# Row maxima sent from ScalarE's queue, weights' maxima amid the projections, weights scaled on ScalarE

## The edit

The row of maxima is sent from ScalarE's own queue, right behind the copy that makes it; SyncE only waits for it to order its loads. The weights are loaded twice: once early, into space that is free until the second buffer of maxima is used, where VectorE takes the absolute maxima between the pieces of the projections; and again later, for the scaling, which ScalarE does (steps 6 to 13), with the rounding constant added. VectorE then only subtracts and clips. ScalarE clears the second buffer of maxima in the place of a DMA. The variance of the second norm is spread over steps 11 and 12, ScalarE normalises its first two wide tiles, and each chunk's main queries are loaded in two halves, one row of maxima apart. GpSimd's clearing of pads comes ahead of the first norm.

```diff
+            for i in range(2):
+                for half in range(2):
+                    source = t[("w1", "w2")[i]].rearrange("(h k p) n -> h p k n", p=P, h=2)[half]
+                    sp.dma_start(raw[:, i, half, :].rearrange("p (k n) -> p k n", k=(1, FT // 2)[i]), source).then_inc(ld_raw[i][half], 16)
...
-            sp.dma_start(qk[0:KROWS, 1, 1, :, :].rearrange("r h t -> r (h t)"),
-                         qk[0:KROWS, 0, 1, :, :].rearrange("r h t -> r (h t)")).then_inc(ld_zero, 16)
...
-            def load_main_q(chunk, b):
+            def load_main_q(chunk, b, copy):
                 for row, heads, cols in shares():
-                    for r in (row, row + 2 * HD):
-                        sp.dma_start(qk[r:r + 2 * HD, b, 0, heads, :].rearrange("r h t -> r (h t)"),
-                                     chunk_of(0, chunk)[:, cols]).then_inc(ld_main[b], 16)
+                    r = row + 2 * HD * copy
+                    sp.dma_start(qk[r:r + 2 * HD, b, 0, heads, :].rearrange("r h t -> r (h t)"),
+                                 chunk_of(0, chunk)[:, cols]).then_inc(ld_main[b], 16)
...
-            def max_row(it, j):
-
+            def after_row(it, j):
                 sp.wait_ge(m_sb, 4 * it + j + 1)
-                sp.dma_start(max_row_of(j), mrow[:, j % 2, :]).then_inc(m_row[j % 2], 16)
...
                 if it:
-                    max_row(it, 0)
+                    after_row(it, 0)
+                    load_main_q(chunk, 0, 1)
                     load_v(p, 0)
...
                     load_main_k(chunk + 1, 1)
-                    load_main_q(chunk + 1, 1)
+                    load_main_q(chunk + 1, 1, 0)
                     extras(p + 1)
-                max_row(it, 2)
+                after_row(it, 2)
+                if it:
+                    load_main_q(chunk + 1, 1, 1)
...
+            pads(0)
+            pads(1)
+            pool.memset(xln_or_v[:, WT * DIM:], 0.0).then_inc(v_clear, 1)
             pool.wait_ge(consts_ok, 2)
             rstd1(0, 0, WT)
...
                 nc.scalar.activation(mrow[:, ph % 2, :], ps[0:HEADS, 7, DIM:DIM + P], ACT.Copy).then_inc(m_sb, 1)
+                act.wait_ge(m_sb, p + 1)
+                act.dma_start(max_row_of(ph), mrow[:, ph % 2, :]).then_inc(m_row[ph % 2], 16)
...
+                if n < 2:
+                    act.wait_ge(wm_ok[n], 1)
+                    clear_maxima(1, n)
                 high_part(n, 0)
...
+            def weight_scaled(i, q):
+
+                act.wait_ge(ld_w[i][q], 16)
...
+                part = (w1f, w2f)[i][:, q * WIDE:(q + 1) * WIDE]
+                nc.scalar.activation(part, part, ACT.Identity, scale=ISW[:, i:i + 1], bias=rnd[:, 0:1]).then_inc(ws_ok[i], 1)
+
+            def first_normalised(tile):
...
+                nc.scalar.activation(xq[:, tile % WT, :], x_sb[:, tile, :], ACT.Identity, scale=rs[:, tile:tile + 1],
+                                     bias=nmr[:, tile:tile + 1]).then_inc(xqa_ok, 1)
...
+                s = 4 * it + j
+                if 6 <= s < 14:
+                    weight_scaled((s - 6) // 4, (s - 6) % 4)
+                if s in (14, 15):
+                    for tile in range(2):
+                        first_normalised(2 * (s - 14) + tile)
...
+            weight_max(0, 0)
             dve.wait_ge(tab_sb, 8)
             for n in range(NWIDE):
                 products(n, 1)
                 if n == 0:
                     mean_over_deviation(1, WT, TILES)
                 v_low(n)
+                if n == 0:
+                    weight_max(0, 1)
+                    weight_max(1, 0)
+                if n == 1:
+                    weight_max(1, 1)
+                if n == 2:
+                    weight_row_max()
...
-                if 5 <= step < 9:
-                    weight_max(0, step - 5)
-                if step == 9:
-                    weight_scale(0)
-                if step in (10, 11):
-                    weight_scaled(0, step - 10)
-                if step in (12, 13):
-                    weight_rounded(0, step - 12)
-                if 11 <= step < 15:
-                    weight_max(1, step - 11)
-                if 10 <= step < 15:
-                    first_bias(step - 10)
-                if step == 14:
-                    variance(2, *PARTS2[0], TILES + PARTS2[0][1], var2_ok)
-                if step == 15:
-                    weight_scale(1)
+                if step == 1:
+                    scales()
+                if step in (2, 3, 4):
+                    biases(step - 2)
+                for i, steps in enumerate(((8, 10), (14, 15))):
+                    if step in steps:
+                        weight_rounded(i, steps.index(step))
+                if step == 11:
+                    variance_sums(2, *PARTS2[0], TILES + PARTS2[0][1])
+                if step == 12:
+                    variance_scaled(2, *PARTS2[0])
+                    variance_done(2, *PARTS2[0], var2_ok)
+                if step == 13:
+                    norm2_factors(0)
...
             last = TAIL - 1
+            quantised(0)
             normalise(last, 1)
             residual(last, 0)
             moments(last, 0)
-            norm2_factors(0)
-            norm2(0)
-            for half in range(2):
-                weight_scaled(1, half)
+            constant_row()
             normalise(last, 2)
             residual(last, 1)
             moments(last, 1)
-            for half in range(2):
-                weight_rounded(1, half)
-            second_bias()
+            quantised(1)
```

More of the change, by code:

```diff
@@ L164, in _build @@
     ld_ctx0, ld_wk, ld_wq = sem("ld_ctx0"), sem("ld_wk"), sem("ld_wq")
-    ld_pos, ld_ctx, ld_x0, ld_x, ld_wv, ld_misc, ld_wf = (
-        sem("ld_" + n) for n in ("pos", "ctx", "x0", "x", "wv", "misc", "wf"))
+    ld_pos, ld_ctx, ld_x0, ld_x, ld_wv, ld_misc = (
+        sem("ld_" + n) for n in ("pos", "ctx", "x0", "x", "wv", "misc"))
     ld_id = sem("ld_id")
@@ L181, in _build @@
     lo_ok = [sem("qlo_ok"), sem("klo_ok")]
-    scr_ok = [sem(f"scr{n}_ok") for n in range(NWIDE)]
+    keys_ok, queries_ok = ([sem(f"{w}{n}_ok") for n in range(NWIDE)] for w in ("keys", "queries"))
     zero_ok, zeros_ok, ld_zero = sem("zero_ok"), sem("zeros_ok"), sem("ld_zero")
@@ L196, in _build @@
     xb_ok, ld_bout = sem("xb_ok"), sem("ld_bout")
-    wm_ok, wm_ps, wma_ok, isw_ok = ([sem(f"{n}{i}") for i in (1, 2)] for n in ("wm_ok", "wm_ps", "wma_ok", "isw_ok"))
+    wm_ok = [sem(f"wm_ok{i}") for i in (1, 2)]
+    ld_raw = [[sem(f"ld_raw{i}_{half}") for half in range(2)] for i in (1, 2)]
+    ld_w = [[sem(f"ld_w{i}_{q}") for q in range(4)] for i in (1, 2)]
+    wm_ps, wma_ok, isw_ok, c12_ok, b2_ok = (sem(n) for n in ("wm_ps", "wma_ok", "isw_ok", "c12_ok", "b2_ok"))
     ws_ok, wu_ok = ([sem(f"{n}{i}") for i in (1, 2)] for n in ("ws_ok", "wu_ok"))
-    bu_ok, ld_w2 = sem("bu_ok"), sem("ld_w2")
+    bu_ok = sem("bu_ok")
     r2_ps, r2_ok, xc_ok = sem("r2_ps"), sem("r2_ok"), sem("xc_ok")
@@ L278, in store_keys @@
                 for i in range(2):
-                    sp.dma_start(rows[i], halves).then_inc(scr_ok[n], 16)
+                    sp.dma_start(rows[i], halves).then_inc(keys_ok[n], 16)
             def store_queries(n):
@@ L287, in store_queries @@
                     sp.dma_start(scr[0][2 * n + c].rearrange("(m x) (h t) -> (x h) m t", x=HD // 2, h=HEADS),
-                                 halves).then_inc(scr_ok[n], 16)
+                                 halves).then_inc(queries_ok[n], 16)
             def store_scratch(n):
@@ L340, in load_weights @@
                 if i:
-                    sp.dma_start(raw.rearrange("p (k n) -> p k n", k=2), source[:, 2 * q:2 * q + 2, :]).then_inc(ld_w2, 16)
+                    sp.dma_start(raw.rearrange("p (k n) -> p k n", k=2), source[:, 2 * q:2 * q + 2, :]).then_inc(ld_w[i][q], 16)
                 else:
-                    sp.dma_start(raw, source[:, q // 2, q % 2 * WIDE:(q % 2 + 1) * WIDE]).then_inc(ld_wf, 16)
+                    sp.dma_start(raw, source[:, q // 2, q % 2 * WIDE:(q % 2 + 1) * WIDE]).then_inc(ld_w[i][q], 16)
             def extras(p):
[L347 to L350, removed]
+                if p in (1, 2):
+                    store_keys(2, p - 1)
+                if p == 3:
                     store_queries(2)
[L352 to L356, removed]
+                if p in (6, 7):
+                    store_keys(3, p - 6)
+                if p == 8:
                     store_queries(3)
-                if 8 <= p < 12:
-                    load_weights(1, p - 8)
+                for i, steps in enumerate(((3, 4, 5, 5), (7, 8, 9, 10))):
+                    for q in range(4):
+                        if steps[q] == p:
+                            load_weights(i, q)
             def loads(it):
@@ L397, in _ @@
             load_main_k(0, 0)
-            load_main_q(0, 0)
+            for copy in range(2):
+                load_main_q(0, 0, copy)
             store_scratch(1)
+            sp.wait_ge(zeros_ok, 4)
```

(113 more changed lines are left out.)

91 lines of the change are left out of this document (33 added, 58 removed).

## What the kernel has to compute

```python
x = x + xattn(layernorm(x), ctx, pos, pos, Wq, Wkv, Wout, bout)   # q = x@Wq, k,v = ctx@Wkv, rope on q and k
x = x + ffn(layernorm(x), W1, b1, W2, b2, s1, s2)

# in ffn: 4-bit fake quantization; the scale of a weight needs the maximum over the whole weight
sw1 = max(abs(W1)) / 7;  W1_q = clip(round(W1 / sw1), -8, 7) * sw1
x_q = clip(round(x / s1), -8, 7) * s1
h   = x_q @ W1_q.T + b1_q;  h_q = clip(round(relu(h) / s2), 0, 15) * s2
sw2 = max(abs(W2)) / 7;  W2_q = clip(round(W2 / sw2), -8, 7) * sw2
out = h_q @ W2_q.T + b2_q
```

## Where the time went without the edit

| what | before |
| --- | --- |
| median of 3 runs | 236.73 us |
| profiled execution's own time / its span | 235.72 / 233.9 us |
| busy: PE, DVE, ACT, POOL | 177.0, 171.3, 146.5, 147.7 us |
| one exponential on ScalarE, 128x512 | 585 ns, 64 times |
| one absolute maximum of weights on VectorE, 128x512 | about 670 ns, 8 times |
| issue of one DMA on ScalarE's queue (three at the start) | 0.44, 0.64, 0.36 us |
| clearing half of an array of maxima on ScalarE, 128x2048 | 1.9 us, twice |
| low half on GpSimd, 128x512 | 1173 and 1158 ns, 32 times each |

### Profiler output for the unedited kernel

One profiled execution on the slowest core, in us unless ns is written; L12 is line 12 of the kernel. 1 busy time (PEld: TensorE's weight loads), 2 busy tenths in 40 slices (PEclk: granted clock), 3 DMA queues, 4 the chain that ended last, 5 costly groups with the idle time before them and its releaser, 6 DMA issues.

```text
span 233.9 us, 5540 instructions
## 1 busy us (share of the span) xinstructions
PE 177.0 (76%) x2082; PEld 118.9 (51%) x2082; DVE 171.3 (73%) x351; ACT 146.5 (63%) x247; POOL 147.7 (63%) x138
## 2 busy tenths in 40 slices
PE   0496999983376999959987977756864868759984
PEld 0262366542175766637665655544544445536663
DVE  2667589889544588854879799997499783779542
ACT  6767565941375788846778467772664564747850
POOL 0399799997356788875588487872596304764100
PEclk9996799999555599995999799996785897979999
DMA  6999994899998887899967679371000000011213
GB/s 135 312 340 222 227 256 146 161 192 273 193 137 234 211 181 199 190 241 213 239 166 181 136 194 188 80 144 34 1 4 0 1 3 0 0 45 48 90 45 135
DMA packets 32541, 33.88 MB, mean 145 GB/s; under 512 B 6412, under 2 KB 29092, under 8 KB 32292
## 3 DMA queue, kind: packets, MB, share of 16 engines
q1 hardware_dynamic: 32192, 33.33, 61.1%
q10 hardware_dynamic: 324, 0.22, 0.4%
HBM read 18.99 MB, written 8.39 MB: 117 GB/s over the span
## 4 chain that ended last, share of the span: by engine, by line
PE 31%; DVE 22%; POOL 19%; issue 13%; ACT 6%; DMA 4%; SPq 2%; ACTq 0%; POOLq 0%; DVEq 0%
PE ps L1213 6%; POOL prod_or_out L499 6%; POOL proj_or_probs L499 5%; POOL rot_or_w L459 5%; PE ps L1302 5%; PE ps L1190 4%; PE ps L1290 4%; DVE trig_or_ffn L975 4%; DVE nmax L873 3%; PE ps L1167 3%; PE ps L1094 3%; DVE prod_or_out L843 3%; DMA proj_w_or_b<-in_wk 2%; DMA qk<-mrow 2%; PE ps L1114 2%
## 5 line engine op out<-in xcount | busy, mean ns | idle before, releaser
L628 ACT ACTIVATE ctx_or_p<-ps 128x512 f32<-128x512 f32 x64 | 37.5, 585 | 34.9 <-PE ps L1167 34.9
L873 DVE TENSOR_REDUCE nmax<-ps 128x8 f32<-128x512 f32 x64 | 42.3, 687 | 16.1 <-PE ps L1114 15.3
L499 POOL TENSOR_TENSOR prod_or_out<-ctx_or_p,prod_or_out 128x512 f16<-128x512 f32 x32 | 37.1, 1173 | 21.8 <-ACT prod_or_out L640 21.8
L499 POOL TENSOR_TENSOR proj_or_probs<-ctx_or_p,proj_or_probs 128x512 f16<-128x512 f32 x32 | 36.6, 1158 | 17.3 <-ACT proj_or_probs L640 17.2
L1114 PE MATMUL ps<-qk,q_st 96*64 96x192 f16 (+2 forms) x416 | 30.3, 266 | 15.4 <-DVE nmax L873 15.2
L1167 PE MATMUL ps<-qk,k_st 97*64 97x192 f16 (+2 forms) x416 | 30.2, 267 | 7.5 <-issue 4.7
L1114 PEld LDWEIGHTS ps<-qk,q_st 96*64 96x64 f16 x416 | 18.8, 127 | 24.0 <-DVE nmax L873 15.0
L459 POOL TENSOR_TENSOR rot_or_w<-prod_or_out 128x512 f32<-128x512 f32 x16 | 23.0, 1454 | 3.3 <-DVE prod_or_out L843 2.8
L1167 PEld LDWEIGHTS ps<-qk,k_st 97*64 97x64 f16 x416 | 17.4, 124 | 13.7 <-issue 11.8
L1213 PE MATMUL ps<-wo,o_buf 128*128 128x256 f32 x64 | 22.6, 486 | 1.1 <-ACT o_buf L648 1.1
L843 DVE TENSOR_TENSOR prod_or_out<-ps,trig_or_ffn 128x512 f32<-128x512 f32 x32 | 20.0, 682 | 4.3 <-PE ps L1094 2.7
(11 more groups left out here) (124 smaller groups left out, 341.7 us busy)
## 6 DMA issues: line engine op xcount, KB each, us to landing
k_scr<-hl_or_h SPq DMA_DIRECT2D x12, 256.0 KB, 4.1
k_st<-k_scr SPq DMA_DIRECT2D x16, 176.0 KB, 3.6
qk<-q_scr SPq DMA_DIRECT2D x32, 88.0 KB, 4.1
xln_or_v<-v_all SPq DMA_DIRECT2D x16, 144.0 KB, 3.1
out_y<-prod_or_out SPq DMA_DIRECT2D x8, 256.0 KB, 2.1
x_sb<-in_x SPq DMA_DIRECT2D x1, 1536.0 KB, 9.6
qk<-qk SPq DMA_DIRECT2D x1, 1536.0 KB, 14.8
q_scr<-proj_or_probs SPq DMA_DIRECT2D x6, 256.0 KB, 3.8
```

The source lines that it names most:

```text
L499: nc.gpsimd.tensor_tensor(p_lo[ph % 2][:, cols], p32[:, g, :], p_hi[ph % 2][:, cols], ALU.subtract).then_inc(plo_ok, 1)
L628: nc.scalar.activation(p32[:, g, :], ps[:, 2 + g % 2, :], ACT.Exp, scale=SM_SCALE).then_inc(exp_ok, 1)
L873: V.tensor_reduce(nmax[:, ph % 2, HG * g:HG * g + HG], ps[:, g % 2, :].rearrange("p (h k) -> p h k", k=SEQ), AX.X, ALU.max, negate=True).t ...
```

## A guess before measuring

VectorE was taken as the limit of the later steps, with ScalarE the limit there after the change. The terms -4 - 5 - 2 + 4 + 1.5 summed to -5.5 us, so 231 us, range 224.5 to 238.

## Timing with the edit

Slower: a run takes 2.2% more time than it did.

The changed kernel takes 241.82 us (median of 4 runs, 241.27 to 242.55) beside 236.82 us for the kernel before: a ratio of 1.0221, 95% interval 1.0176 to 1.0266. The profiled execution took 241.27 us, its span is 239.2 us (before 235.72 and 233.9).

A forecast was written before the change was run, and what follows sets the result against it.

The forecast's parts named there:

- the later steps: Late steps of about 7 us, limited by VectorE, would take about 6.3 us; over six steps about 4 us saved.
- the tail: After the steps: ScalarE normalises tiles two steps earlier and the second weight's scaling is gone; 5 us saved.
- the first row: Head of the steps: the first row of maxima no longer stands behind loads in SyncE's queue; 2 us saved.
- the projections: Before the steps: longer maxima and row maxima enter VectorE's busy chain, two clearings delay ScalarE; 4 us lost.
- step 13: At this step VectorE must wait for GpSimd's power behind a whole low part; 1.5 us lost.
- The strongest way to the other side: ScalarE's row issue in 16 steps and late query halves eat 9 us or more: 240 us; slower outcome 0.13.

## Looking back

### Why the prediction was wrong

**The main cause: GpSimd's clearings held VectorE's casts at the head.** The change moved GpSimd's clearings of pads ahead of the first norm and dropped the wait (`pool.wait_ge(consts_ok, 4)`) that had kept the clearing of the ones columns of the values behind VectorE's casts. In the changed kernel two clearings run on GpSimd from 11.13 to 15.71 us, and a cast on VectorE that takes 0.23 us elsewhere takes 4.68 and ends at 15.79. The factor of the first norm stands behind it in line, ScalarE's norm starts at 15.85 and not at 10.42 us, TensorE stands idle for 5.8 us, and the first rotary products come 7.25 us later (28.53 for 21.28 us). About 1 us of this is the work of the moved pads, which hold VectorE's first scalings (1.27 us for 0.23). With the dropped wait alone put back the cast takes 0.23 us again, and the first products come 5.05 us earlier than in the changed kernel. With this order alone put into the kernel before, the ratio was 1.0272 (1.0184 to 1.0359); with GpSimd's old order put back into the changed kernel, all else left in, it was 1.0009 (0.9963 to 1.0055). So the order is both enough for the slowdown and needed for it. By their own dependences the clearings are off the critical path; they reach it by holding VectorE.

The Trainium skill says of this, in "SBUF — State Buffer", section "Who interferes with whom", that VectorE's copies, casts and scalings can run in a mode that takes a port pair shared with GpSimd, and that the second to issue waits for the whole instruction of the first. This trace agrees: the cast was held to within 0.1 us of the clearings' end, while twelve row statistics beside the same clearings in the kernel before took 4.02 us, and 4.00 without them in the changed kernel. Two things the trace does not show: that it is a port that is shared, and which of the two issued first (the cast is shown from 11.11, the clearing from 11.13 us). Nor does every instruction of GpSimd hold a cast: one of the same shape at 10.52 us took 0.23 beside GpSimd's power (10.15 to 11.18).

**The steps that failed.** The sum forecast 5.5 us less, and the span grew by 5.3. Two terms make more than the whole difference. The first is missing: the sum listed the later steps, the tail, the first row, the projections and step 13, and put the head before the first products at nothing, without a reason, though the change moves GpSimd's work there; the head grew by 7.25 us. The second is the later steps, where 4 us less were expected and 4.6 more came, as told below. The other terms came out some 5 us better together than forecast. So with GpSimd's old order put back the kernel was still not 5.5 us faster: 235.55 us beside 235.33.

GpSimd had stood idle for 8 us before its first power, so clearings moved there could look free. The profile before held the warning: a scaling of VectorE that takes 0.17 us took 1.27 beside the same clearings and ended within 0.04 us of them (19.44 and 19.40).

**The later steps: 4 us saved expected, 4.6 lost.** The prediction took six steps of about 7 us, held by VectorE, and expected about 6.3 with ScalarE as the limit. In the kernel before only three intervals between rows of maxima were such steps (6.90 to 6.92 us); four others took 5.82 us, at GpSimd's pace. The copies of the fourth and the fourteenth row in ScalarE's timeline, two of the kernel before and two of the changed kernel, show the loss: 69.42 us between them, and 74.06.

```profile
78.79 0.27 ACT L596 ACTIVATE mrow<-ps 32x128 f16<-32x128 f32 x1
...
148.21 0.25 ACT L596 ACTIVATE mrow<-ps 32x128 f16<-32x128 f32 x1
...
84.23 0.27 ACT L611 ACTIVATE mrow<-ps 32x128 f16<-32x128 f32 x1
...
158.29 0.25 ACT L611 ACTIVATE mrow<-ps 32x128 f16<-32x128 f32 x1
```

For a step by itself the mechanism was right: with a scaling on ScalarE it took 6.47 us, close to the 6.3 expected, and ScalarE was the limit, with no idle time in a step but the 0.64 us around the issue of the row (0.51 of it the issue itself). ScalarE's timeline of one step of the changed kernel:

```profile
134.60 0.25 ACT L611 ACTIVATE mrow<-ps 32x128 f16<-32x128 f32 x1
134.88 0.51 ACTq L613 DMA_DIRECT2D qk<-mrow  x1
135.49 0.60 ACT L666 ACTIVATE ctx_or_p<-ps 128x512 f32<-128x512 f32 x1 [0.64 <-POOL proj_or_probs L510]
...
140.10 0.37 ACT L687 ACTIVATE o_buf<-ps 128x256 f32<-128x256 f32 x1
140.36 0.80 ACT L648 ACTIVATE trig_or_ffn<-trig_or_ffn,rnd,sc 128x512 f32<-128x512 f32 x1
141.07 0.25 ACT L611 ACTIVATE mrow<-ps 32x128 f16<-32x128 f32 x1
141.35 0.54 ACTq L613 DMA_DIRECT2D qk<-mrow  x1
```

But steps that GpSimd had paced at 5.82 us became 6.47 too, which was not in the sum. The next interval between rows grew to 10.75 us (141.07 to 151.82), of which TensorE stood 2.9 us for queries. Those follow on SyncE's queue behind a store of queries and its landing, as the chain that ended last in the changed kernel shows (start, us, what):

```profile
126.42 1.04 SPq L293
127.50 3.10 DMA q_scr<-proj_or_probs
131.03 1.93 SPq L316
...
137.69 5.31 DMA qk<-q_scr
143.04 0.64 PE ps L1220 x5
```

Putting back either of the two alone does not win the stretch back. With the dropped wait put back and the rows on SyncE's queue again, steps without a wait for loads fell to 5.82 to 6.06 us, but waits for queries rose from 6.6 to 11.5 us. With the queries loaded whole in the changed kernel the waits for them fell from 6.7 to 2.7 us, but from the first row to the last it took 113.05 us for 112.56. In five traces with the rest of the change, the two of these among them, the fourth and the fourteenth row are 73.2 to 76.2 us apart; without it 69.4, and 70.7 with GpSimd's new order alone. What would bring these steps back to 69 us stays open.

**The row at the head of the steps: 2 us expected.** TensorE's wait for it fell from 2.9 to 0.7 us, and the first three intervals between rows from 20.86 us (57.93 to 78.79) to 18.04 (66.19 to 84.23): 2.8 us. Right in mechanism and roughly in size.

**The projections: 4 us lost expected, 1.0 measured** (36.65 to 37.66 us from the first products to the first row). VectorE's busy time grew by 3.6 us (31.79 to 35.41), nearly as counted, but most of it fell into waits that were there already: VectorE's idle time there fell from 4.9 to 2.3 us. A stretch in which VectorE was busy for 27.82 of 30 us did not mean that every addition lengthens it.

**Step 13: 1.5 us lost expected, 1.4 measured.** Here steps and rows are counted from 0, as in the code. VectorE waited 4.5 us for GpSimd's power, and the interval of rows there was 13.71 us. The kernel before had its own such interval of 12.17 us one row later, where the variance was computed at once. So from row 13 to row 15 the loss is 1.4 us (19.07 and 20.46 us).

**The tail: 5 us saved expected, 6.2 measured** (66.62 to 60.45 us). ScalarE's early second norm of the first two wide tiles took the four pieces (4.27 us) out of VectorE's chain as predicted, and of TensorE's two waits (7.3 us) one was left (3.5).

**The strongest way to the other side** named ScalarE's issue in every step and late second halves, and gave 240 us. The time came near it for another reason: an early step without a scaling stayed at 5.81 us with the issue in it, and the changed kernel with whole queries had a ratio of 1.0223. The time that it gave was met by luck; that queries would land late was right (6.7 us in three waits), but without the halves, at 2.7 us of such waits, the kernel was no faster.

### What to carry to other kernels

Before moving work into an engine's idle time, look at what runs on the other engine at that moment: clearings on GpSimd that no cast depends on still delayed a cast on VectorE by 4.45 us (4.68 less 0.23), and everything behind them in line. A short instruction with a long duration, ending together with one on the other engine, is how such a hold shows in a timeline. A prediction needs a term for every stretch of the program that the diff touches, also for one where the moved work seems free.

### What was not expected of the hardware

A cast held by GpSimd was held through two clearings in a row (4.58 us for the two, 2.35 and 2.66 each), not released between them. The held cast counts as busy: VectorE shows 17.63 us of work in the head of the changed kernel and 11.46 before, though it had only 1.2 us of new work there, one maximum of weights.

Eight transposes took 1.94 us after TensorE's idle stretch and 1.21 us without it, and sixteen more 1.88 and 1.06, which makes 1.55 of the 1.8 us that the head lost beyond the norm's delay (7.25 less 5.43 us). With the dropped wait alone put back the same eight took 1.94 us too, where TensorE had stood idle for 1.7 us just before them. The granted clock alone does not explain it: from 18 to 22 us it was 0.50 in the changed kernel and 1.00 in the kernel before with GpSimd's new order, with the same durations of the transposes. What slowed them stays open.
